# Rebuilding the setup of a graph network: edge columns kept in SBUF, low-digit maps turned by TensorE, DRAM clears issued in another stage

## The edit

One block, `begin`, takes the place of five phases: the edge columns are loaded first and stay in SBUF, the digits and the order test are made from them, only the `dst` list is written to DRAM, and `x` and the first layer's weights load after the edges. The other weights load inside `count_keys`, on SyncE's queue after the first two tiles' loads. In `count_keys` the low-digit maps are made by comparing a broadcast load of the digits with the partition number, turned by 28 TensorE transposes per tile and copied from PSUM by ScalarE in two halves; the high-digit maps are still made by VectorE, 98 wide. The clears are issued by ScalarE at the start of `send_in_order`; their constants are set by GpSimd in `begin`.

```diff
--- before.py
+++ after.py
-def start(c, g, a):
+def constants(c):
 ...
+def weight_loads(c, a, w1, att):
+    loads = [
+        (c.bias0[:], row(a["L0_gnn_b"])),
+        (w1[:], a["L1_gnn_W"]),
+        (c.bias1[:], row(a["L1_gnn_bias"])),
+        (c.w3[0:D, :, :], a["L3_gnn_weight"].rearrange("r i o -> i r o")),
+        (c.w3[D:P, :, :], a["L3_gnn_weight"].rearrange("r i o -> i r o")),
...
+    return loads
-def write_list(c, order, columns):
...
-def find_disorder(c, order, flag):
...
-def counting_sort(c, order, other, clears):
+def begin(c, g, a, by_dst, by_src, flag, recs, own, far, zero, none1):
...
+        for f, e in enumerate((others, keys, kinds)):
+            for lo, hi in zip(cuts, cuts[1:]):
+                loads.append((cols[lo:hi, f, :], e[lo * EC:hi * EC].rearrange("(p j) -> p j", j=EC)))
+            loads.append((cols[full:full + 1, f, 0:rest], e[full * EC:N_EDGES].rearrange("(p j) -> p j", p=1)))
+        loads.append((next_key[0:full - 1, :], keys[EC:full * EC].rearrange("(p j) -> p j", j=EC)[:, 0:1]))
...
+        edge_loads = len(loads)
+        loads += [
+            (c.x[0:96, :, :], a["x"][0:96 * NC, :].rearrange("(p c) f -> p c f", c=NC)),
...
+            (c.w0b[:], a["L0_gnn_W"][P:3 * D, :]),
+        ]
...
+                for k, s in enumerate(by_pool):
+                    pool.dma_start(seed[:, k:k + 1], spread(a["x"][0:1, 0:1], [P, 1])).then_inc(s.sem, 16)
+                    s.counted(16)
+                st.mark(nc.gpsimd.memset(zero[:], 0.0))
+                st.then(nc.gpsimd.memset(none1[:], 0.0))
+                st.then(nc.gpsimd.memset(none1[:, :, D + 1], -BIG))
+                st.close()
+                for s in by_pool:
+                    pool.wait_ge(s.sem, 16)
...
+                for s in by_sp[0:edge_loads]:
+                    dve.wait_ge(s.sem, 16)
+                cut_digits(nc, st, own, part[:], cols[:, 0, :])
+                dve.sem_inc(c.dve_gave.sem, 1)
+                cut_digits(nc, st, far, part[:], cols[:, 1, :])
+                st.mark(nc.vector.tensor_copy(dst_recs[:, :, 0], cols[:, 1, :]))
...
+                st.mark(nc.vector.tensor_tensor(falls[:, 0:EC - 1], cols[:, 1, 0:EC - 1], cols[:, 1, 1:EC], ALU.is_gt))
...
+            @block.sync
+            def _(sp):
+                for n, (dst, src) in enumerate(loads):
+                    if n in (0, 4, 8):
+                        sp.wait_ge(c.dve_step.sem, n // 4 + 1)
+                    if n == edge_loads:
+                        sp.wait_ge(c.dve_step.sem, 4)
...
+                for n, target in enumerate((c.highs_d, c.lows_d)):
+                    sp.wait_ge(c.act_gave.sem, 2 * n + 2)
+                    sp.dma_start(target[0:lanes * P, :].rearrange("(b j) p -> j b p", j=P), across[n][:, 0:lanes, :])\
+                        .then_inc(c.moved.sem, 16)
...
+                sp.dma_start(records(by_dst.list), dst_recs[:]).then_inc(c.moved.sem, 16)
...
+def counting_sort(c, order, other, a, recs, own, far, clears, w1, att):
...
-            with nc.Block() as block:
-                @block.sync
-                def _(sp):
-                    sp.dma_start(recs[:], records(order.list)).then_inc(c.moved.sem, 16)
...
-        store_lists(c, own)
-        count_keys(c, order, own, start, clears)
-        send_in_order(c, order, other, recs, own, far, start)
+        count_keys(c, order, own, start, weight_loads(c, a, w1, att), att, w1)
+        send_in_order(c, order, other, recs, own, far, start, clears)
...
-def count_keys(c, order, own, start, clears):
+def count_keys(c, order, own, start, jobs, att, w1):
+    HK = K // 2
...
-        maps = [c.sb(f"maps{s}", [P, 2, K, P], BF16, ctx) for s in range(2)]
+        low = [c.sb(f"low{s}", [P, K * P], BF16, ctx) for s in range(2)]
+        low_map = [c.sb(f"low_map{h}", [P, HK, P], BF16, ctx) for h in range(2)]
+        high_map = [c.sb(f"high_map{s}", [P, K, NC], BF16, ctx) for s in range(2)]
...
+        turn = [c.ps(f"turn{h}", [P, HK + 2, P], BF16, ctx) for h in range(2)]
             @block.sync
             def _(sp):
-                for dst, src in clears:
+                def load(i, s):
+                    sp.dma_start(low[s][:], everywhere(c.lows_d, 2 * K * i + s * K, P)).then_inc(c.loaded[s].sem, 16)
+
+                load(0, 0)
+                load(0, 1)
+                for dst, src in jobs:
                     sp.dma_start(dst, src).then_inc(c.stored[0].sem, 16)
...
+                with sp.Fori(0, EIT - 1) as i:
+                    for s in range(2):
+                        sp.wait_ge(c.pe_gave.sem, c.pe_gave.at(4 * i + (2 * s + 2)))
+                        sp.sem_inc(c.sp_turn.sem, 1)
+                        load(i + 1, s)
...
+            @block.scalar
+            def _(act):
+                with act.Fori(0, EIT) as i:
+                    for s in range(2):
+                        for h in range(2):
+                            act.wait_ge(c.pe_gave.sem, c.pe_gave.at(4 * i + (2 * s + h + 1)))
+                            act.sem_inc(c.act_turn.sem, 1)
+                            act.wait_ge(c.copied[h].sem, c.copied[h].at(2 * i + s))
+                            nc.scalar.activation(low_map[h][:], turn[h][:, 0:HK, :], ACT.Copy).then_inc(c.act_gave.sem, 1)
...
-                        dve.wait_ge(c.taken[s].sem, c.taken[s].at(i))
-                        for half in range(2):
-                            nc.vector.tensor_tensor(
-                                maps[s][:, half, :, :],
-                                spread(own[:, half, bass.ds(2 * K * i + s * K, K)][:, :, None], [P, K, P]),
-                                spread(c.iota_row[:][:, None, :], [P, K, P]), ALU.is_equal)\
-                                .then_inc(c.mapped[s].sem, 1)
+                        dve.wait_ge(c.loaded[s].sem, c.loaded[s].at(16 * i + 16))
+                        nc.vector.tensor_scalar(low[s][:], low[s][:], c.lane[:], None, ALU.is_equal)\
+                            .then_inc(c.maps_made.sem, 1)
+                        dve.wait_ge(c.copied[1].sem, c.copied[1].at(2 * i + (s - 1)))
+                        nc.vector.tensor_tensor(
+                            high_map[s][:], spread(own[:, 0, bass.ds(2 * K * i + s * K, K)][:, :, None], [P, K, NC]),
+                            spread(c.iota_row[:, 0:NC][:, None, :], [P, K, NC]), ALU.is_equal).then_inc(c.mapped[s].sem, 1)
...
+                def turn_half(n, s, h):
+                    pe.wait_ge(c.act_gave.sem, c.act_gave.at(n - 1))
+                    pe.sem_inc(c.pe_turn.sem, 1)
+                    for k in range(HK):
+                        j = HK * h + k
+                        last = nc.tensor.transpose(turn[h][:, k, :], low[s][:, P * j:P * j + P], c.ident_bf[:])
+                    last.then_inc(c.pe_gave.sem, 1)
+
+                def tally(n, s, h):
+                    pe.wait_ge(c.act_gave.sem, c.act_gave.at(n + 1))
+                    pe.sem_inc(c.pe_turn.sem, 1)
+                    for k in range(HK):
+                        last = nc.tensor.matmul(counts[0:NC, 0:P], high_map[s][:, HK * h + k, :], low_map[h][:, k, :],
+                                                start=False, stop=False, skip_group_check=True)
+                    last.then_inc(c.copied[h].sem, 1)
+
+                def both_slots(i, last):
+                    for s in range(2):
+                        n = 4 * i + 2 * s
+                        turn_half(n + 1, s, 1)
+                        pe.wait_ge(c.mapped[s].sem, c.mapped[s].at(i + 1))
+                        pe.sem_inc(c.pe_turn.sem, 1)
+                        tally(n, s, 0)
+                        if not (last and s):
+                            pe.wait_ge(c.maps_made.sem, c.maps_made.at(2 * i + (s + 2)))
+                            pe.sem_inc(c.pe_turn.sem, 1)
+                            turn_half(n + 2, 1 - s, 0)
+                        tally(n + 1, s, 1)
...
-def send_in_order(c, order, other, recs, own, far, start):
+def send_in_order(c, order, other, recs, own, far, start, clears):
...
             @block.scalar
             def _(act):
+                for dst, src in clears:
+                    act.dma_start(dst, src).then_inc(c.stored[0].sem, 16)
+                c.stored[0].counted(16 * len(clears))
+
                 act.wait_ge(c.dve_step.sem, c.dve_step.at(4))
                 with act.Fori(0, EIT) as i:
...
+                act.wait_ge(c.stored[0].sem, c.stored[0].at(16 * len(clears)))
...
-        write_list(c, by_dst, [a["dst"], a["src"], a["edge_type_16"]])
-        write_list(c, by_src, [a["src"], a["dst"]])
-        find_disorder(c, by_dst, unsorted)
-        radix_sort(c, by_dst, only_unsorted, unsorted)
         with ExitStack() as while_sorting:
-            clears = cleared_rows(c, while_sorting)
-
-            counting_sort(c, by_src, by_dst, clears)
...
+            begin(c, only_unsorted, a, by_dst, by_src, unsorted, recs, own, far, zero, none1)
```

(234 more changed lines are left out.)

87 lines of the change are left out of this document (20 added, 67 removed).

## The computation

```python
edge_index = jnp.stack([src, dst])
x = _layernorm(x + _L0_gnn_ref(x, src, dst, W, b))                 # Chebyshev, sums by dst
x = _layernorm(x + _L1_gnn_ref(x, edge_index, ...))                # attention, sums by dst
x = _layernorm(x + _L2_gnn_ref(x, ..., row=src, col=dst))          # 3 diffusion steps, sums by src
x = _layernorm(x + _L3_gnn_ref(x, ..., src, dst, edge_type_16))    # 16 relations, sums by dst
```

## The kernel as it stood

| what | before |
|---|---|
| median of the runs | 21543.91 us |
| profiled execution, its own time | 21544.12 us |
| span of its trace | 21542.3 us |
| `start` ends, first list phase begins | 78 us |
| first list phase's loads | from 83.16 us |
| count phase (first clear issued to first load of `send_in_order`) | 177.82 to 612.99 us |
| busy from 170 to 620 us: PE, DVE, ACT | 178.61, 430.98, 3.52 us; granted clock 0.61 |
| busy from 1000 to 1400 us (`send_in_order`): PE, DVE, ACT, POOL | 250.50, 343.88, 183.43, 300.42 us; granted clock 0.88 |
| scatters of `send_in_order` | 657.2 to 2659.5 us |

### One profiled run, no edit

How to read it: one execution, slowest core, us unless ns; L and a number is a source line. 1 busy time by engine, 2 the same in 40 slices (tenths; PEclk the granted TensorE clock), 3 DMA queues, 4 the chain that set the end, 5 groups by cost and what they waited for, 6 DMA issues and landing times. The chain is left out here.

```text
span 21542.3 us, 197155 instructions
## 1 busy us (share of the span) xinstructions
PE 5321.5 (25%) x48714; PEld 4627.1 (21%) x48910; DVE 13673.9 (63%) x35861; ACT 4845.1 (22%) x6432; POOL 13014.6 (60%) x13769
## 2 busy tenths in 40 slices
PE   2566500000000300006222263222452222630002
PEld 2444300000000300004222263222452222620001
DVE  7888733323332288886788884888866888933332
ACT  0344300000000288872000072000350000720000
POOL 0577777777777376652777705777327776037774
PEclk7888855555555555556555586555775555865555
DMA  3111122212221044441566683333663333932221
GB/s 135 43 46 47 42 56 52 52 46 53 53 52 46 24 151 151 145 143 51 169 186 188 185 311 103 103 103 104 206 217 94 103 104 104 327 137 52 51 52 37
DMA packets 1347154, 2327.82 MB, mean 108 GB/s; under 512 B 964979, under 2 KB 978560, under 8 KB 1334410
## 3 DMA queue, kind: packets, MB, share of 16 engines
q1 hardware_dynamic: 876650, 1339.12, 18.6%
q0 software_dynamic: 438176, 568.82, 12.0%
q10 hardware_dynamic: 32256, 419.08, 4.8%
HBM read 1341.14 MB, written 984.90 MB: 108 GB/s over the span
## 5 line engine op out<-in xcount | busy, mean ns | idle before, releaser
L1170 POOL DMA_INDIRECT rows<-table,index x4704 | 4440.9, 944 | 1790.3 <-issue 1500.1
L2261 POOL DMA_INDIRECT rows<-table,index x4704 | 4499.3, 956 | 1556.2 <-issue 1526.7
L1192 DVE TENSOR_TENSOR_SCAN rows<-keep,carry,rows 128x28 f32<-128x28 f32 x10752 | 1930.5, 257 | 4015.2 <-DMA rows<-table,index 4015.2
L2312 PE MATMUL row_sums<-masked,own_low 128*128 128x98 f32 x9408 | 1508.5, 340 | 4607.3 <-DVE masked L2363 4607.3
L2312 PEld LDWEIGHTS row_sums<-masked,own_low 128*128 128x128 f32 x9408 | 1485.6, 254 | 4630.5 <-issue 4630.5
L1006 POOL DMA_INDIRECT src_spare<-send,rank_i x1568 | 1507.5, 961 | 1091.8 <-DVE rank_i L920 606.1
L2335 DVE TENSOR_TENSOR_SCAN own<-keep,carry,fill 128x28 f32<-128x28 f32 x10752 | 1930.4, 264 | 13.5 <-DMA fill<-fill 13.5
L1273 PE MATMUL extra<-carry,spills 128*128 128x64 f32 x1176 | 270.6, 423 | 6589.6 <-DVE spills L1256 6589.6
L1663 POOL DMA_INDIRECT rows<-table,index x1568 | 1484.1, 947 | 533.0 <-issue 488.8
L1247 POOL DMA_INDIRECT rows<-scanned,index x588 | 557.9, 949 | 2059.0 <-ACT index L1235 1881.6
L1273 PEld LDWEIGHTS extra<-carry,spills 128*128 128x128 f32 x1176 | 257.2, 330 | 6603.4 <-issue 6603.4
(11 more groups left out here) (378 smaller groups left out, 17582.3 us busy)
## 6 DMA issues: line engine op xcount, KB each, us to landing
scanned<-sums ACTq DMA_DIRECT2D x56, 4620.0 KB
rows<-table,index POOLq DMA_INDIRECT x10976
scanned<-rows SPq DMA_DIRECT2D x168, 896.0 KB
fill<-fill SPq DMA_DIRECT2D x168, 896.0 KB, 7.8
xrows<-rows SPq DMA_DIRECT2D x168, 896.0 KB
rows<-xrows SPq DMA_DIRECT2D x168, 896.0 KB, 4.7
low<-low_maps SPq DMA_DIRECT2D x168, 896.0 KB
scanned<-y ACTq DMA_DIRECT2D x168, 896.0 KB
```

The source lines that it names most:

```text
L1170: pool.indirect_dma_start(out=rows[s][:, k, :], out_offset=None, in_=table, in_offset=at_rows(index[s][:, k:k + 1])).then_inc(c.gathered[s ...
L1192: st.mark(nc.vector.tensor_tensor_scan(rows[s][:, :, f], keep[s][:], rows[s][:, :, f], carry[:, f:f + 1], ALU.mult, ALU.add))
L2261: pool.indirect_dma_start(out=rows[s][:, k, :], out_offset=None, in_=c.table2, in_offset=at_rows(index[s][:, k:k + 1])).then_inc(c.gathere ...
L2312: last = nc.tensor.matmul(row_sums[:, 0:NC], own_low[:, k, :], masked[:, k, :], start=False, stop=False, skip_group_check=True)
```

## On the chip

The kernel now needs 0.9% less time.

The changed kernel takes 21352.06 us (median of 4 runs, 21345.66 to 21366.51) where the kernel before, measured beside it, takes 21546.75 us. The ratio is 0.991, with a 95% interval of 0.9895 to 0.9925.

What follows compares the result with a forecast made beforehand. It took the count phase as bound by VectorE before and by each slot's turn-and-load round after. Gains of 134 (beginning) and 61 (counting) less 62 (clears) gave 133 us: 21411, with contention 21415 us, range 21365 to 21475.

Steps and rivals of the forecast that it cites:

- The pace of the count phase: Count phase: 5.5 us per tile, set by a load issued after its slot's turn, landing in 6 to 7.6 us.
- VectorE's new work: Count phase, per tile: one compare of 1.17 us and a 98-wide map of 2.97 us, 4.1 us in all.
- The weights: Count phase, between second and third load: all weights take some 55 us, the large load holding SyncE's queue 35.91 us.
- its tail: End of the count phase: 16 us added after the 61 us and the 54 tiles of 5.5 us.
- The beginning: Before the count phase: counting starts at 44 us instead of near 178 us, 134 us gained.
- The clears: Ranking stage: ScalarE issues them before its first rank activation, TensorE and VectorE wait, about 62 us lost.
- The sum: Whole kernel: 134 + 61 - 62 = 133 us gained, 21411 us, with a little contention 21415.
- the strongest way to the slower side: Count phase: turned maps take 9 us per tile, time near 21605 us; slower by over 0.2% given chance 0.02.

## Afterwards

### Why the prediction was right in direction and wrong in size

The kernel became 195 us faster, 21352.1 us, where the terms of the forecast add up to 133 us. The main cause of the gain is VectorE's work in the count phase: 4.2 us per tile in place of 7.8, which cut the phase from 435.2 to 276.2 us. With both maps made by VectorE again and all else kept, the phase took 436.9 us and the kernel 21530.9 us. That takes back nearly all of the gain, since what is left, 100 us gained at the beginning and 77 us lost on the clears, nearly cancels.

- **The pace of the count phase.** This is the step that failed most. The forecast had 374 us for the phase, from 5.5 us per tile, because a load is issued only after its slot is turned and was put at 6 to 7.6 us to land, and because TensorE's 56 matrices were priced at its low clock. Measured were 276.2 us and 4.27 us per tile, close to VectorE's own 4.16 us. So the step had the wrong limit: VectorE still set the pace, not the round of turning and loading a slot. The 7.6 us were the median of only the first four loads of the ranking stage, the first two of which took 10.6 us; all 56 of them, each with a load of the high digits beside it, had a median of 4.4 us, and the count phase's own loads had 4.3 us (with the high maps 128 wide). The row had been read over too short a stretch. The 0.112 us per matrix were from a granted clock of about 0.6, with TensorE busy 42% of the time; with twice the matrices it was busy 81% and was granted 0.99, and a matrix cost 0.068 us. At the old price 56 matrices would take 6.3 us per tile (an estimate, 56 x 0.112), more than VectorE's 4.16, so the higher clock is a condition of this pace; no run held it low. With the high-digit map 128 wide, VectorE's work grew by 48 us and the phase by 31.3 us, so VectorE sets the pace and the loads are just behind. This step was worth 66 us: 54 x 5.5 = 297 us against 54 x 4.27 = 231.

- **VectorE's new work** was forecast at 1.17 + 2.97 us and measured at 1.15 + 3.01. One compare with the partition number costs 1.15 us for 3584 values, a map of as many values made by comparing two spread operands 3.88 us. The Trainium skill, "VectorE: DVE Perf Modes", section "Why `tensor_tensor` can't do 2×_2P or 4×", says that `tensor_tensor` cannot use the modes 2×_2P and 4×, since its second tensor takes the read port that they need. The trace agrees in direction: 0.32 ns per value in each partition against 1.08.

- **The weights.** They were put at 55 us before the third load, since the large one had held SyncE's queue for 35.91 us. That row was misread: the large weights stood behind the load of 31 rows of `x`. In the changed kernel, where `x` has landed before the weights are asked for, the two large ones were issued in 1.38 us and all weights in about 30 us. VectorE waited 23.25 us for the third tile. The phase's part up to the third tile was 36 us instead of 61, and its tail came out 7 us shorter than the forecast's 16.

- **The beginning.** The count phase was forecast to start at 44 us, a gain of 134, and started at 77.65 us, a gain of 100.2. The same 31-row load is most of the reason. It moved 28 GB/s, and behind it a store of 8 KB took 30.57 us to issue. With the 31 rows loaded as 16, 14 and 1, the store took 6.61 us and the count phase began at 56.26 us. The other 12 us are the stretch behind the store of the `dst` list, for which the forecast left almost nothing: in that run it was issued at 44.47 us, where the forecast had the count phase begin, and carried data until about 51 us. The changed kernel has the same stretch, 12.5 us from that store's issue to the first load of the count phase. No run altered it.

- **The clears.** Forecast was a loss of 62 us because ScalarE issues them before the activations that TensorE and VectorE wait for. The stage grew by 77.2 us and ScalarE was held for 81.09 us, and TensorE stood 67.2 us waiting for ScalarE, so the mechanism stood and the size was 15 us short. The row given for it showed the other wait, ScalarE's for TensorE. And it is not a matter of which engine issues them, but of what stands behind them. Issued by SyncE behind the first two tiles' loads, they let ScalarE start at once and still cost as much (2159.4 us for the stage against the changed kernel's 2153.8), since the third tile's load stood behind them and VectorE waited 81.60 us for it. Issued one per tile, the same 59 MB cost nothing: 2077.8 us for the stage against 2076.5 without clears, and 21285.3 us for the kernel.

- **The sum.** Forecast was -134 - 61 + 62 = -133 us. Measured was -100.2 - 159.0 + 77.2 = -182 us in the stages that changed. The count phase was forecast 98 us too long (66 for the pace, 25 for the weights, 7 for the tail), the beginning 34 us too short and the clears 15 us too cheap, so that the total was off by only 49 us: it is luck that the errors partly cancel. The last 17 us of the traces' difference lie in the four layers, whose code is the same and whose time varied between 18836.2 and 18873.3 us over seven traces; no cause was sought for them.

The direction was right for the reason given: all three stretches lie on the path, VectorE's old maps bounded the count phase, and the strongest way to the slower side, turned maps at 9 us per tile, did not come near.

### What to carry to other kernels

Take the price of a load from all loads of its kind, not from the first few: the first four had a median of 7.6 us here, the 56 had 4.4. Take the price of a matmul from a stretch at the clock that the new code will have, or give it a range, since a matrix cost 0.112 us at a granted clock of 0.59 and 0.068 at 0.99. When an issue takes tens of microseconds, look at what was put into the same queue before it, not at the transfer named in the row. Put nothing that is wanted soon behind a batch of bulk stores: one per tile, they filled idle DMA time, while in one batch they cost 77 us in one queue and 83 in the other.

### What the runs showed of the hardware

- A load of 31 partitions (759.5 KB) moved at about 28 GB/s, by what the DMA carried while it was left alone; the stretch from 8 to 16 us before the change, with the 96-partition load in it, had 223. At 28 GB/s it needs 27.8 us, about as long as the slow stretch after `x` in both traces (25 to 28 GB/s from 24 to 48 us before, and from 36 to 60 us after). The same rows loaded as 16, 14 and 1 ended that stretch. The Trainium skill, "DMA: Bandwidth & Descriptors", section "Why a DMA increments its semaphore by 16 and not by 1", says that a transfer uses the largest number of engines up to 16 that divides the outer dimension of both its sides. By that rule 31 gives one; the trace agrees with its 28 GB/s at a DMA share of 0.07, near one engine in sixteen.
- TensorE's granted clock in the count phase was 0.59 with 42% busy before, and 0.99 with 81% busy after. At the phase's start it read 0.50 from 77 to 85 us and 0.84 from 85 to 95, fell to 0.50 in the idle stretch, read 0.61 from 113 to 120 us and 1.00 from 120 to 125.
- DMA at 421 GB/s from the clears did not slow the ranking's engines (VectorE 96% busy from 380 to 420 us, against 86% in the ranking without clears, 1000 to 1400 us of the kernel before). It is a load behind the clears in the same queue that waited: with the clears issued by SyncE it was issued at 437.62 us and landed at about 506 us. With the clears in ScalarE's queue, VectorE was 97% busy from 450 to 490 us beside DMA at 421 GB/s.
